# Keys instead of queries on GpSimd's queue, and four projections of the second head group inside the first attention steps

## The edit

GpSimd issues the key copies of heads 1 to 3, after the wait that SyncE also makes for the keys; SyncE issues all queries of the first group and head 0's keys. Units 4 and 5 leave the front: unit 4 comes after score 0, units 5 and 6 after score 1, unit 7 after score 2, on all three engines.

```diff
-        late = {0: (QF - 2,), 1: (QF - 1,)}
-        late_low = {0: (QF - 3,), 1: (QF - 2, QF - 1)}
+        late = {0: (QF - 4,), 1: (QF - 3, QF - 2), 2: (QF - 1,)}
+        late_low = {0: (QF - 4,), 1: (QF - 3, QF - 2), 2: (QF - 1,)}
 
-        pool_copies = [(1, 0), (2, 0), (3, 0)]
+        pool_copies = [(1, 1), (2, 1), (3, 1)]
...
             def place(b):                       # GpSimd
 
-                for which in range(2):
-                    pool.wait_ge(qk_lo_ready, at(b, QF, 3 + which))
-                    pool.sem_inc(passed, 1)
-                    for hh in range(HG):
-                        if (hh, which) in pool_copies:
-                            place_head(pool, 0, hh, which)
+                pool.wait_ge(qk_lo_ready, at(b, QF, 4))
+                pool.sem_inc(passed, 1)
+                for hh, which in pool_copies:
+                    place_head(pool, 0, hh, which)
...
                 if after is not None:           # ScalarE, front
                     roots(after)
-                for f in range(4, QF - 2):
-                    qk_high(b, f)
...
                     values(b + 1, 3)            # VectorE, end of attention
-                    qk_low(b + 1, 4)
...
                     values(0, f)                # VectorE, before the first batch
-            qk_low(0, 4)
...
                     project_v(b, f)             # TensorE, rest_of_front
-                for f in range(4, QF - 2):
-                    project_qk(b, f)
```

## The computation

```python
y   = einsum('nm,bmd->bnd', adj, x) @ weight + bias
x   = layernorm(x + y)                                 # first half
q, k, v = x @ Wq + bq, x @ Wk + bk, x @ Wv + bv        # eight heads
scores  = q @ k^T / sqrt(32) + (1 - adj) * -1e9
x   = layernorm(x + (softmax(scores) @ v) @ Wo + bo)   # second half
```

## Where the time went without the edit

| | |
|---|---|
| median of three runs | 1556.25 us |
| the profiled execution's own time, its span | 1554.06 us, 1551.9 us |
| TensorE matmuls busy | 1467.3 us, 95% |
| VectorE, ScalarE, GpSimd busy | 1161.2, 1097.1, 296.8 us |
| chain that ended last: TensorE, DMA, SyncE's queue | 70%, 4%, 2% |
| mean granted TensorE clock | 0.98 of full speed |

### Profiler output for the unedited kernel

How to read it: one execution, slowest core, us unless ns; L and a number is a source line. 1 busy time by engine, 2 the same in 40 slices (tenths; PEclk the granted TensorE clock), 3 DMA queues, 4 the chain that set the end, 5 groups by cost and what they waited for, 6 DMA issues and landing times.

```text
span 1551.9 us, 43322 instructions
## 1 busy us (share of the span) xinstructions
PE 1467.3 (95%) x15936; PEld 1230.9 (79%) x15936; DVE 1161.2 (75%) x2420; ACT 1097.1 (71%) x2008; POOL 296.8 (19%) x429
## 2 busy tenths in 40 slices
PE   7999997899989998999899989998999899998996
PEld 6888886688868887888688878887788778887885
DVE  5544344788768886888688858885888688878886
ACT  4221211798769876998599859985998589868995
POOL 6222421010122112211221122102111211122111
PEclk9999998999999999999999999999999999999998
DMA  6113123600081007200630054003500270017000
GB/s 207 55 54 108 55 81 115 157 2 3 2 206 42 2 2 176 72 2 3 150 97 3 2 124 124 2 3 91 156 3 2 64 184 2 2 34 185 2 2 28
DMA packets 64710, 101.08 MB, mean 65 GB/s; under 512 B 7536, under 2 KB 50160, under 8 KB 64496
## 3 DMA queue, kind: packets, MB, share of 16 engines
q1 hardware_dynamic: 61040, 88.76, 21.4%
q0 software_dynamic: 3456, 9.44, 2.8%
HBM read 31.07 MB, written 16.78 MB: 31 GB/s over the span
## 4 chain that ended last, share of the span: by engine, by line
PE 70%; DMA 4%; issue 3%; DVE 3%; SPq 2%; ACT 2%; DVEq 0%; ACTq 0%; POOL 0%
PE psum L1067 26%; PE psum L1042 18%; PE psum L1088 17%; PE psum L1002 4%; DMA k_parts<-probsT 4%; PE psum L1011 3%; SPq L623 2%; DVE psum L876 1%; PE psum L979 1%; PE psum L1074 1%; DVE probsT L889 1%; DVE probsT L842 0%; ACT probsT L750 0%; ACT x L750 0%; ACT probs L798 0%
## 5 line engine op out<-in xcount | busy, mean ns | idle before, releaser
L876 DVE CUSTOM_DVE_ANT_0 psum<-psum,mask 128x1024 f32<-128x1024 f32 x512 | 628.7, 1228 | 168.0 <-PE psum L1042 154.5
L798 ACT ACTIVATE probs<-psum,far 128x1024 f32<-128x1024 f32 x512 | 573.7, 1120 | 72.9 <-DVE far L876 66.0
L1067 PE MATMUL psum<-ident,probs 128*128 128x128 f32 x4096 | 534.0, 273 | 0.5
L1067 PEld LDWEIGHTS psum<-ident,probs 128*128 128x128 f32 x4096 | 472.9, 140 | 69.9 <-ACT probsT L784 11.6
L1042 PE MATMUL psum<-k_parts,q_parts 96*128 96x512 f32 x1024 | 370.6, 443 | 47.1 <-DMA k_parts<-probsT 36.6
L784 ACT ACTIVATE probsT<-psum 128x512 f32<-128x512 f32 x512 | 304.8, 595 | 24.2 <-PE psum L1067 22.9
L1088 PE MATMUL psum<-probsT,v 128*32 128x128 f32 x8192 | 276.7, 276 | 2.4 <-ACT probsT L791 2.4
L889 DVE COPY probsT<-psum 128x512 f32<-128x512 f32 x384 | 260.2, 678 | 0.0
L1088 PEld LDWEIGHTS psum<-probsT,v 128*32 128x32 f32 x8192 | 208.0, 109 | 45.4 <-issue 39.8
L1042 PEld LDWEIGHTS psum<-k_parts,q_parts 96*128 96x128 f32 x1024 | 157.6, 192 | 108.8 <-issue 81.5
L705 POOL TENSOR_TENSOR recip_wide<-recip,ones 128x128 f32<-128x128 f32 x128 | 51.3, 401 | 719.5 <-DVE recip L894 719.5
(11 more groups left out here) (90 smaller groups left out, 1615.2 us busy)
## 6 DMA issues: line engine op xcount, KB each, us to landing
k_parts<-probsT SPq DMA_DIRECT2D x96, 128.0 KB, 4.1
q_parts<-q_staged SPq DMA_DIRECT2D x96, 128.0 KB, 2.5
k_parts<-x SPq DMA_DIRECT2D x96, 128.0 KB, 2.5
q_parts<-probsT POOLq DMA_DIRECT2D x72, 128.0 KB, 5.4
xin<-in_x SPq DMA_DIRECT2D x8, 1024.0 KB, 6.6
x_rows<-h SPq DMA_DIRECT2D x8, 1024.0 KB, 8.8
x<-x_rows SPq DMA_DIRECT2D x8, 1024.0 KB, 8.3
h<-x_rows SPq DMA_DIRECT2D x8, 1024.0 KB, 5.6
```

The source lines that it names most:

```text
L798: act.activation(probs[:, i % 2], slot(i), ACT.Exp, bias=far[:, i:i + 1], scale=-1.0, accum_out=sums[:, i // HG, i % HG:i % HG + 1]).then_ ...
L876: dve.tensor_tensor_reduce(slot(i), slot(i), mask[:, i // HG % NT, :], 1.0, FAR, ALU.add, ALU.min, far[:, i:i + 1]).then_inc(masked, 1)
L1067: ins = pe.transpose(psum[:, ring_bank(kind, i), t * P:(t + 1) * P], probs[:, i % 2, kt * P:(kt + 1) * P], ident[:])
```

## Forecast, written ahead of the run

Between batches a transfer, head 0's last key copy, was taken to bound the kernel. Terms: 2.80 - 0.41 - 1.33 = 1.06 us a batch, over eight batches about 8.5 us slower, to 1565 us, range 1551 to 1577 us.

## Timing with the edit

New time over old: 1.0042, so close to no change.

The median of ten runs is 1561.85 us (1558.61 to 1565.7) against 1556.01 us before (ten runs): a ratio of 1.0042, interval 1.0031 to 1.0053, so 5.8 us slower. The profiled execution took 1564.72 us, span 1562.6 us, and is one of the longer ones.

The account below looks back on a forecast made before the run.

Parts of the forecast that it names:

- The moved units: Behind scores 0 and 1, units 4 and 5 add six matmuls each, 1.40 us apiece, 2.80 us a batch.
- The earlier start: At a batch's start, GpSimd's copies wait for the same keys as SyncE's, so score 0 starts about 1.33 us sooner.
- Little is absorbed: Behind score 0, waits for the exponential take up only about 0.41 us of the moved units' 2.80 us a batch.
- The other side: Between batches, head 0's last key copy lands 4.58 us sooner, leaving 1.78 us a batch, about 1542 us; chance of faster 0.20.

## Looking back

### Why the prediction was right, and which of its terms were not

The forecast was slower, 1565 us; 1561.85 us was measured, inside the range. The main cause was the one it named. Units 4 and 5 had run in time in which TensorE was idle anyway, until head 0's last key copy landed; behind scores 0 and 1 they delay everything. With the keys on GpSimd's queue and the units left in the front the kernel took 1541.6 us; with the units moved as well, 1561.85 us. Moved alone, with the queries on GpSimd's queue as before, the units brought score 0 no sooner (12.54 us after SyncE's first query issue, 12.75 before), lengthened TensorE's wait for the keys from 36.6 to 56.2 us in all, and the kernel took 1580.1 us. And on the faster kernel with the keys on GpSimd's queue, twelve matmuls more per batch behind scores 0 and 1, with no eviction more, took 1560.4 us: TensorE's time in this place alone costs 18.8 us, where the moved units cost 20.2.

**The moved units: near as a total, not in the parts.** The prediction held that taking two units out of the front frees nothing, and counted them at 1.40 us each less 0.41 us of waits that they would fill, 2.39 us a batch, 19.1 us in all. With the old queue order nothing was freed, and moved alone they cost 25.6 us (1580.1 against 1554.5 us). With the keys on GpSimd's queue the end of the front does count: score 0 comes at 10.88 us with the units in the front and at 9.44 us without them, 1.44 us a batch sooner. Against that, the stretch from score 0 to the first attend matmul grew by 4.35 us, from 15.51 to 19.86 us, where twelve matmuls more alone made 2.46 us (17.97 us). What is left of the two, 2.9 us a start, is what the units cost beside the new queue order, 20.2 us by the medians; that the predicted 19.1 us are near it is partly luck.

**The earlier start: too small.** It was put at 1.33 us a batch, by which GpSimd's traffic starts later. Measured over the eight batches, score 0 starts at 9.44 us after SyncE's first query issue instead of 12.75, 3.31 us sooner: 1.87 us with the new queue order alone, the other 1.44 us when the units also leave the front. A lead at the start of a transfer was not all: with GpSimd's nine copies issued ahead of it, head 0's last key copy needed 8.68 us to land in the fourth batch. After the change SyncE had issued all three by 749.64 + 2.12 = 751.76 us, and score 0 ran at 757.25 us, 5.49 us later; the median of head 0's key copies is 4.8 us. The size of the packets is no reason for it: in those 8.68 us GpSimd's queue sent 336 packets with 0.92 MB and SyncE's 372 with 1.01 MB, 2.7 KB on average on both. No run here separates the order of issue from the load on the DMA engines, so why the copy lands so much sooner stays open.

**"Little is absorbed": the wrong sign.** From score 0 to the first attend matmul the prediction added 2.39 us. Measured were 19.86 - 15.00 = 4.86 us. They are, per batch and to within 0.01 us: 2.78 us of units no longer in the front (TensorE leaves it at 5.40 instead of 8.18 us); 1.04 us of a new wait of score 1 for head 1's queries (8.3 us in all), which had come early from GpSimd's queue; 1.16 us of a new wait of the second transposes for unit 7's remainder (9.3 us in all), since unit 7 now comes a step later; 0.29 us of slower matmuls (busy time 1469.6 against 1467.3 us); less 0.40 us of shorter waits for exponentials (8.5 to 5.3 us in all). Two errors of opposite sign, 2.0 us too little gain and 2.5 us too little cost, nearly cancelled. That the total came so close is luck; that the units behind the scores outweigh the earlier start is what the prediction had right. (These sums are of the profiled executions, whose spans differ by 10.7 us; the medians differ by 5.8 us, since the one of after took 1564.72 us and the one of before 1554.06 us.)

**The other side, 1542 us, was half there.** It rested on the keys landing 4.58 us sooner while the units cost 2.80 us. The keys alone did give 1541.6 us, but without the moved units, and score 0 came 1.87 us sooner; that the two numbers meet is chance.

**The clock was not in the forecast.** Around score 0, behind TensorE's wait for the keys, the granted clock falls to its lower level, and how long it stays there differs from batch to batch. Stretches behind score 0 in the fourth and in the seventh batch after the change (length, busy time of TensorE, its weight loads, VectorE, ScalarE, GpSimd, granted clock, share of the DMA engines, GB/s):

```profile
757.20:761.20 4.00, 3.61 (x8) 2.32 (x8) 1.29 (x2) 0.31 (x1) 1.32 (x3) 0.57 0.82 206
761.20:765.20 4.00, 3.74 (x16) 3.10 (x17) 2.79 (x4) 2.37 (x5) 0.00 (x0) 1.00 0.95 254
...
1241.40:1245.40 4.00, 3.15 (x8) 1.99 (x8) 1.38 (x3) 0.81 (x2) 1.32 (x3) 0.60 0.88 223
1245.40:1249.40 4.00, 3.36 (x8) 2.69 (x9) 1.95 (x3) 0.97 (x2) 0.00 (x0) 0.50 0.94 276
1249.40:1253.40 4.00, 4.00 (x12) 3.15 (x12) 1.01 (x2) 1.67 (x3) 0.00 (x0) 0.62 0.28 94
```

Behind a wait of 4.1 us each, the clock is at its full level (1.00, 2.4 GHz) four microseconds after score 0 in one batch and at the half level (0.50, 1.2 GHz) in the other, and the starts take 27.97 and 31.28 us. Of the 3.31 us between them 0.89 us is a longer wait for head 1's queries (1.49 against 0.60 us); in the rest the same matmuls run slower, each of the twelve behind score 1 at 0.63 us instead of 0.39. How much of the median the clock makes was not isolated. The kernel before has such stretches too: over the whole execution its granted clock is 0.980, after the change 0.977. Filling the idle time with matmuls whose result nobody reads shortened the stretch from score 0 to the first attend matmul to 16.94 us but put score 0 itself 3.0 us later; in that run the four starts at full clock took 1.3 to 1.6 us less over this stretch than the four others.

### What to carry to other kernels

Work that runs in a wait is free only there: before moving it out, ask which wait it fills and whether the move shortens that wait. A change of two halves is best timed in halves; here one half gained 12.9 us and the other cost more than that. When a queue's order is changed to bring one transfer sooner, look for the next transfer that was early until then, because it becomes the next wait.

### What the runs showed of the hardware that was not expected

**Going back to the top of the loop costs TensorE microseconds.** With the keys on GpSimd's queue and the units in the front, score 0 waits in six of the eight batches no longer for keys but for "issue", time without any releaser that the profile shows: 18.0 us in all, up to 3.9 us each. Six of the eight batches enter their first step by the jump back to the top of the loop; the first enters from ahead of the loop, the last has its own copy of the code behind it. With unit 4's matmuls run four times more in the front of the whole change the six wait 13.0 us, and the first and the last batch start score 0 directly behind the front. The DMA packets fit a wait for instructions. The queues in the 3 us ahead of score 0 (packets, MB, share of 16 engines), keys alone, in the fourth batch and then in the last:

```profile
q0 software_dynamic: 160, 0.41, 58.3%
q1 hardware_dynamic: 131, 0.37, 38.8%
q8 instruction: 1, 0.02, 1.9%
q14 instruction: 2, 0.02, 1.8%
```

```profile
q0 software_dynamic: 168, 0.45, 60.2%
q1 hardware_dynamic: 92, 0.23, 38.1%
```

In all six batches with the wait one packet of 16 KB on the instruction queue q8 starts 2.6 to 2.9 us before score 0, though the waits are 2.1 to 3.9 us long; in the other two there is none within 7 us ahead of it. The trace does not name the engine that the packet is for. The Trainium skill, "Runtime: NRT & Kernel Launch", Instruction fetch mechanics, says that a taken branch to code that is not at hand must fetch it by DMA before the engine goes on. The trace agrees in that only the batches that jump have the wait and the packet, and that the DMA engines are busy with the copies at that time; that the wait is a fetch was not tried by a run. Before the change such a wait would lie under the 36.6 us of waiting for keys. It also goes far to say why the gain of the keys alone was 12.9 us and not the 23 us expected: score 0 came at 10.88 us instead of 9.2, 13 us over the eight batches.

**The same shows on VectorE.** After the change the first mask starts 1.1 to 2.1 us behind the end of score 0, with "issue" as its releaser, in the six batches that jump, and 0.2 us behind it in the first and the last. In the fourth batch score 0 has ended by 758.30 us:

```profile
759.60 1.23 DVE L872 CUSTOM_DVE_ANT_0 psum<-psum,mask 128x1024 f32<-128x1024 f32 x1 [5.75 <-issue]
```

There it cost nothing: the exponential that needs this mask started at 761.48 us, behind unit 4's eviction on ScalarE.
